# A two-layer graph network: the low part of a node tile split in its own first quad, leftover edge tiles in batches of two

## What was changed

In `project`, `split_lo` of a tile moves from ahead of the fourth quad of the tile ahead into the tile's own first quad, behind `compare`. TensorE waits for the high part ahead of a tile's first quad, and for the low part only ahead of its second. In `setup` and `aggregate`, the leftover count of a half is rounded up to batches of two; a batch does two edge tiles one after the other, and each has a semaphore of its own for its gather. Some semaphores are now shared by both layers.

```diff
@@ setup, vector
+                    nc.vector.tensor_copy(apart_i, apart)
+                    dve.drain()
+                    nc.vector.tensor_scalar(apart_i, apart_i, 2, None, ALU.arith_shift_right)
+                    dve.drain()
+                    nc.vector.tensor_copy(fours, apart_i)
+                    dve.drain()
+                    nc.vector.scalar_tensor_tensor(fours, fours, 4.0, apart, ALU.mult, ALU.is_equal)
+                    dve.drain()
+                    nc.vector.tensor_tensor(fours, fours, upper[0:NW, 0:NW], ALU.mult)
...
-                    nc.vector.tensor_scalar(tl[0:NW, 2:3], tl[0:NW, 2:3], float(-SPAN), 0.0, ALU.add, ALU.max).then_inc(dve_steps, 1)
+                    nc.vector.tensor_scalar(tl[0:NW, 2:3], tl[0:NW, 2:3], float(-SPAN), 0.0, ALU.add, ALU.max)
+                    dve.drain()
+                    nc.vector.tensor_scalar(left_i[0:NW, :], tl[0:NW, 2:3], float(BATCH - 1), None, ALU.add)
+                    dve.drain()
+                    nc.vector.tensor_scalar(left_i[0:NW, :], left_i[0:NW, :], 1, None, ALU.arith_shift_right)
+                    dve.drain()
+                    nc.vector.tensor_copy(tl[0:NW, 2:3], left_i[0:NW, :]).then_inc(dve_steps, 1)
@@ project, vector
-                    def quad(g, par, s, turn, far):
+                    def quad(g, par, s, turn, far, tile=None, slot=0):
                         collect(g, par)
                         compare(g, par, s, turn)
+                        if tile is not None:
+                            split_lo(tile, slot)
                         compare_rest(g, par, s, far)
                         sum_sources(g).then_inc(row_free, 1)
 
                     def tq(g, par, i, s, slot, r, more):
-                        if s == 3 and not (isinstance(i, int) and i == NT - 1):
-                            split_lo(i + 1, 1 - slot)
-                        quad(g, par, s, i, more)
+                        quad(g, par, s, i, more, i if s == 0 else None, slot)
...
-                    split_lo(0, 0)
@@ project, tensor
                         if s == 0:
+                            pe.wait_ge(hi_ready, i + 1)
+                        if s == 1:
                             pe.wait_ge(lo_ready, i + 2)
@@ aggregate
+                        turn = eng.value_load(turn_i[0:1, ds(2 * t + g, 1)], min_val=0, max_val=TE * NT)
                         with eng.If(more > 0):
                             with eng.Fori(0, more) as j:
-                                body(start(lo + SPAN + j), off + j, g)
+                                for m in range(BATCH):
+                                    body(start(lo + SPAN + BATCH * j + m), off * BATCH + BATCH * j + m, turn + j, m, g)
...
-                        gather(gbuf[2 * SLOTS], idx_x).then_inc(got_x, 16)
+                        gather(gbuf[2 * SLOTS], idx_x).then_inc(got_x[par][g][m], 16)
...
-                        pe.wait_ge(got_x, 16 * e + 16)
+                        pe.wait_ge(got_x[par][g][m], 16 * j + 16)
```

More of the change, by code:

```diff
@@ L28 @@
 SLOTS = 5
+BATCH = 2
 TCOL = TE + SPAN + 6
@@ L91, in gnn_kernel @@
         off_i = sb("off_i", [1, NW], I32)
+        turn_i = sb("turn_i", [1, NW], I32)
         any_i = sb("any_i", [1, NT], I32)
@@ L127, in gnn_kernel @@
         row_in = [sem(f"row_in{s}") for s in range(QUAD)]
+        per_tile = [sem("ag_" + m) for m in "aux wone agg_done scaled var inv nb".split()]
         quads = [sem("pr_" + m) for m in "rfree ohS ohT oh2 picked2 pdone".split()]
@@ L215, in setup @@
             itile = arena[:, 4608:4608 + NW]
+            left_i = arena[:, 4484:4485].bitcast(I32)
+            apart_i = arena[0:NW, 4160:4160 + NW].bitcast(I32)
+            apart = arena[0:NW, 11032:11032 + NW]
+            fours = arena[0:NW, 11096:11096 + NW]
             gfwd = arena[:, 4700:4700 + QUAD]
@@ L246, in _ @@
                     pool.iota(node_mid[:, :], [[P, NT]], base=-MID, channel_multiplier=1,
+                              allow_small_or_imprecise_dtypes=True).then_inc(const, 1)
+                    pool.iota(apart, [[1, NW]], base=128, channel_multiplier=-1,
                               allow_small_or_imprecise_dtypes=True).then_inc(const, 1)
@@ L317, in _ @@
                     dve.wait_ge(pe_steps, 2)
-                    dve.wait_ge(const, 9)
+                    dve.wait_ge(const, 10)
+                    nc.vector.tensor_copy(apart_i, apart)
[7 more added lines that the diff above has]
+                    nc.vector.tensor_tensor(fours, fours, upper[0:NW, 0:NW], ALU.mult)
                     nc.vector.tensor_reduce(tmm[0:G, 0:QUAD], ps[2][0:G, :].rearrange("p (a e) -> p a e", a=QUAD), AX.X, ALU.min)
@@ L373, in _ @@
                     dve.wait_ge(pe_steps, 5)
-                    nc.vector.tensor_copy(r2.rearrange("p (b n) -> p b n", b=3)[:, :, 0:NW],
-                                          ps[7][0:1, 0:3 * P].rearrange("p (b n) -> p b n", b=3)[:, :, 0:NW])
+                    nc.vector.tensor_copy(r4.rearrange("p (b n) -> p b n", b=4)[:, :, 0:NW],
+                                          ps[7][0:1, 0:4 * P].rearrange("p (b n) -> p b n", b=4)[:, :, 0:NW])
                     dve.drain()
-                    for b, table in enumerate((lo_i, more_i, off_i)):
-                        nc.vector.tensor_copy(table[:, :], r2[:, b * P:b * P + NW])
-                    nc.vector.tensor_reduce(rows[0:1, 400:400 + NT], r2[:, P:P + NW].rearrange("p (t g) -> p t g", g=2), AX.X, ALU.add)
+                    for b, table in enumerate((lo_i, more_i, off_i, turn_i)):
+                        nc.vector.tensor_copy(table[:, :], r4[:, b * P:b * P + NW])
+                    nc.vector.tensor_reduce(rows[0:1, 450:450 + NT], r2[:, P:P + NW].rearrange("p (t g) -> p t g", g=2), AX.X, ALU.add)
                     dve.drain()
-                    nc.vector.tensor_copy(any_i[:, :], rows[0:1, 400:400 + NT])
+                    nc.vector.tensor_copy(any_i[:, :], rows[0:1, 450:450 + NT])
                     dve.wait_ge(q_in, 64)
@@ L433, in _ @@
                 def _(pe):
-                    pe.wait_ge(const, 9)
+                    pe.wait_ge(const, 10)
                     pe.wait_ge(dve_steps, 1)
@@ L461, in _ @@
                     nc.tensor.matmul(ps[7][0:1, P:P + NW], tl[0:NW, 2:3], ident[0:NW, 0:NW], start=True, stop=True)
-                    nc.tensor.matmul(ps[7][0:1, 2 * P:2 * P + NW], tl[0:NW, 2:3], upper[0:NW, 0:NW], start=True, stop=True).then_inc(pe_steps, 1)
+                    nc.tensor.matmul(ps[7][0:1, 2 * P:2 * P + NW], tl[0:NW, 2:3], upper[0:NW, 0:NW], start=True, stop=True)
+                    nc.tensor.matmul(ps[7][0:1, 3 * P:3 * P + NW], tl[0:NW, 2:3], fours, start=True, stop=True).then_inc(pe_steps, 1)
                     pe.wait_ge(dve_steps, 8)
@@ L1014, in _ @@
                     for g in range(2):
-                        lo = nc.s_assert_within(dve.value_load(lo_i[0:1, g:g + 1], min_val=0, max_val=TE), 0, TE + 1,
+                        lo = nc.s_assert_within(dve.value_load(lo_i[0:1, g:g + 1], min_val=0, max_val=TE), 0, TE + BATCH,
                                                 skip_runtime_bounds_check_because="a half starts in front of an edge tile, or behind the last")
@@ L1256, in aggregate @@
             rows_in = [sem(f"ag{n}_rows{s}") for s in range(1 if first else 2)]
[L1257 to L1260, removed]
+            used, agg_free, epi_done, vec_in = [sem(f"ag{n}_{m}") for m in "used agg_free epi vec".split()]
+            aux_staged, wone_ready, agg_done, scaled, var_ready, inv_ready, nb_ready = per_tile
+            pairs0 = n * NT * SPAN
+            got_x = [[[sem(f"ag{n}_xgot{par}{g}{m}") for m in range(BATCH)] for g in range(2)] for par in range(2)]
             idx_x_ready, aux_x_ready, wone_x_ready, used_x, held_x = [
@@ L1272, in start @@
             def start(k):
-                return nc.s_assert_within(k, 0, TE + 1, skip_runtime_bounds_check_because=
+                return nc.s_assert_within(k, 0, TE + BATCH, skip_runtime_bounds_check_because=
                                           "every half starts in front of an edge tile, or behind the last")
@@ L1310, in gather, with half_x @@
                                                        bounds_check=NPAD - 1, oob_is_err=False)
-                    def half_x(k, e, g):
+                    def half_x(k, e, j, m, par, g):
                         pool.wait_ge(idx_x_ready, e + 1)
                         hold(pool, SLOTS).then_inc(held_x, 1)
-                        gather(gbuf[2 * SLOTS], idx_x).then_inc(got_x, 16)
+                        gather(gbuf[2 * SLOTS], idx_x).then_inc(got_x[par][g][m], 16)
                     def node_tile(t, par, begin=0):
@@ L1324, in node_tile @@
                                 gather(gbuf[2 * (i % SLOTS) + g], idx[par][:, g * SPAN + i:g * SPAN + i + 1]).then_inc(got[i % SLOTS], 16)
-                        leftover(pool, some, t, half_x)
```

(25 more changed lines are left out.)

## The computation

```python
def gat_conv(x, ei, W, a_src, a_dst, bias, heads, out_ch, concat):
    xl = (x @ W).reshape(n, heads, out_ch)
    alpha_src = einsum('nhc,hc->nh', xl, a_src)
    alpha_dst = einsum('nhc,hc->nh', xl, a_dst)
    e = leaky_relu(alpha_src[src] + alpha_dst[dst], 0.2)
    e = exp(e - segment_max(e, dst)[dst])
    alpha = e / (segment_sum(e, dst)[dst] + 1e-16)
    out = segment_sum(xl[src] * alpha[:, :, None], dst)
    ...
h = relu(layernorm(x))
h1 = relu(layer_norm(gat_conv(h, ...W1...), g1, be1)) + (h @ Wr1 + br1)
h2 = layer_norm(gat_conv(h1, ...W2...), g2, be2) + (h1 @ Wr2 + br2)
out = x + h2
```

## Where the time went without the edit

| | |
|---|---|
| median of 3 runs | 2634.54 us |
| profiled execution, its own time | 2634.25 us |
| span of the profile | 2632.5 us |
| busy: PE / DVE / ACT / POOL | 81% / 62% / 17% / 51% |
| first projection | about 248 us, to some 590 us |
| aggregation of layer 1 | about 640 to 1510 us |
| second projection | about 1520 to 1826 us |
| aggregation of layer 2 | about 1850 us to the end |

### Its profile

How to read it: one execution, slowest core, us unless ns; L and a number is a source line. 1 busy time by engine, 2 the same in 40 slices (tenths; PEclk the granted TensorE clock), 3 DMA queues, 4 the chain that set the end, 5 groups by cost and what they waited for, 6 DMA issues and landing times. The chain is left out here.

```text
span 2632.5 us, 56052 instructions
## 1 busy us (share of the span) xinstructions
PE 2137.0 (81%) x16880; PEld 1510.5 (57%) x16881; DVE 1620.0 (62%) x4609; ACT 456.2 (17%) x958; POOL 1344.6 (51%) x1543
## 2 busy tenths in 40 slices
PE   1186989881999999999999298897489888888886
PEld 0186777761666666666666188886245545555454
DVE  6664777776577777776665556666355455554554
ACT  1143111112121112111111211111111111111111
POOL 1620000002788887888776200000488888888885
PEclk9999999995999999999999699998799999999998
DMA  3343445443799999999896445454688888888883
GB/s 111 125 167 129 150 147 149 146 130 105 274 342 333 326 330 340 331 322 325 315 325 215 151 151 156 154 158 128 210 282 274 285 282 283 278 276 284 280 283 117
DMA packets 204596, 603.46 MB, mean 229 GB/s; under 512 B 42715, under 2 KB 50047, under 8 KB 204526
## 3 DMA queue, kind: packets, MB, share of 16 engines
q0 software_dynamic: 112224, 380.95, 42.5%
q1 hardware_dynamic: 92302, 221.68, 25.4%
HBM read 625.17 MB, written 56.14 MB: 259 GB/s over the span
## 5 line engine op out<-in xcount | busy, mean ns | idle before, releaser
L1308 POOL DMA_INDIRECT whi<-xl_d,idx_t x686 | 757.9, 1105 | 162.4 <-issue 158.2
L198 POOL TENSOR_TENSOR spare<-spare 128x1 f32<-128x1 f32 x502 | 138.8, 277 | 841.6 <-DVE idx_t L1019 761.1
L1449 DVE TENSOR_TENSOR arena<-arena 128x256 f32<-128x256 bf16 (+1 forms) x1000 | 274.7, 323 | 374.6 <-PE ps L1659 366.6
L1599 PE MATMUL ps<-whi,arena 128*64 128x384 f32 x1600 | 314.6, 523 | 128.9 <-DMA whi<-xl_d,idx_t 87.0
L1308 POOL DMA_INDIRECT wlo<-xl_d,idx_t x294 | 334.0, 1136 | 79.5 <-issue 78.6
L1594 PE MATMUL ps<-whi,arena 128*64 128x256 f32 x2400 | 286.6, 387 | 38.0 <-DVE arena L1449 35.9
L1621 PE MATMUL ps<-whi,wlo 128*128 128x384 f32 (+1 forms) x1100 | 258.5, 376 | 0.0
L1599 PEld LDWEIGHTS ps<-whi,arena 128*64 128x64 f32 x1600 | 106.8, 141 | 250.0 <-issue 199.5
L1594 PEld LDWEIGHTS ps<-whi,arena 128*64 128x64 f32 x2400 | 161.5, 137 | 135.0 <-issue 66.6
L1621 PEld LDWEIGHTS ps<-whi,wlo 128*128 128x128 f32 x1100 | 195.5, 196 | 55.0 <-issue 46.0
L1594 PE MATMUL ps<-wlo,arena 128*64 128x256 f32 x1608 | 196.7, 385 | 3.5 <-ACT arena L1354 3.5
(11 more groups left out here) (284 smaller groups left out, 3200.1 us busy)
## 6 DMA issues: line engine op xcount, KB each, us to landing
arena<-qrow_d SPq DMA_DIRECT2D x208, 256.0 KB, 3.4
arena<-hT_d SPq DMA_DIRECT2D x50, 384.0 KB, 3.1
arena<-in_x SPq DMA_DIRECT2D x48, 384.0 KB, 5.0
xl_d<-arena SPq DMA_DIRECT2D x50, 256.0 KB, 2.2
arena<-xl_d SPq DMA_DIRECT2D x25, 512.0 KB, 6.7
hT_d<-arena SPq DMA_DIRECT2D x25, 512.0 KB
arena<-hT_d SPq DMA_DIRECT2D x25, 512.0 KB, 3.6
wlo<-hT_d SPq DMA_DIRECT2D x25, 512.0 KB
```

Of the source, the lines that this page charges most:

```text
L198: return pool.tensor_tensor(spare[:, slot:slot + 1], spare[:, 7:8], spare[:, 7:8], ALU.mult)
L1308: return pool.indirect_dma_start(out=buf, out_offset=None, in_=xl_d[n][:, :], in_offset=bass.IndirectOffsetOnAxis(ap=ap, axis=0), bounds_c ...
L1449: last = nc.vector.tensor_tensor(wone[:, i % SLOTS, g, :, :], onehot[par][:, g, i, :].unsqueeze(1).to_broadcast([P, H, HALF]), w_w[par][:, ...
L1599: nc.tensor.matmul(rows_of(agg[par][b], g)[:, 0:CUT], weights[:, 0, :], rows[:, b * CUT:(b + 1) * CUT], start=begin, stop=False, skip_grou ...
```

## Forecast, written ahead of the run

The prediction took TensorE to pace the projections, with VectorE making it wait once a tile. Terms -29 (first projection), -31 (second), +16 (extra half tiles), +3 (setup) gave -41 us: 2594 us, range 2576 to 2614.

## Measured

Run time went down by 1.2%.

| | before | changed |
|---|---|---|
| median of 4 runs | 2631.61 us | 2601.05 us |
| lowest to highest | 2624.47 to 2637.14 | 2597.76 to 2606.20 |
| ratio, 95% interval | | 0.9884 [0.9857, 0.9910] |
| profiled execution: own time, span | 2634.25, 2632.5 us | 2606.20, 2604.5 us |

The kernel is 31 us (1.2%) faster. 2594 us was forecast, with 2576 to 2614 as the range. The two spans differ by 28.0 us, and they show two large movements against each other.

The account below looks back on a forecast made before the run.

Parts of the forecast that it names:

- What bounds the projections: Both projections: TensorE sets the pace, and once a tile VectorE makes it wait, idling 2.42 us for ScalarE's high part (second projection).
- Second projection, -31 us forecast: Subtraction moved behind the first quad's comparisons: that quad grows about 1.2 us against 1.5 us slack; about 31 us back.
- the 33.2 us of waits: Second projection: TensorE's waits for one-hot rows, taken as the whole stage's charge, 33.2 us.
- First projection, -29 us forecast: Same wait, 43.0 us in all; VectorE needs about 12 us a tile against TensorE's 11.7; 29 us back.
- A residue of 8 us of waits: First projection: VectorE ends near its limit, so some 8 us of TensorE's waits stay.
- Setup, +3 us forecast: Setup: a few small operations add about 3 us.
- The extra half tiles, +16 us forecast: Aggregations: batches of two add one needless half tile a layer, a serial chain of 8 us each, 16 together.
- The way to the other side: Projections: longer first quad makes TensorE wait as long later; only extra half tiles remain, about 2654 us; slower by over 0.5%: 0.02.

## Looking back

### Why the prediction was right in its direction and range, and what it mis-sized

**The main cause.** Two things moved the time. In the two projections VectorE no longer stands for the high part, which ScalarE writes late, ahead of comparisons that TensorE needs: with that move alone the kernel took 2565.2 us, ratio 0.974, 67 us less than before. The rest of the change gave back 36 us of that (2601.05 - 2565.22). Each layer has one leftover half tile, so a batch of two does one more for nothing: with batches of one the changed kernel took 2571.3 us, so the extra half tiles cost 29.8 us. The other 6.1 us are those of the longer setup, one more table read in the leftover loop and the other semaphores together; the intervals of those two ratios (0.971 to 0.977 and 0.973 to 0.980) overlap.

**What bounds the projections** was read rightly. The forecast said that TensorE sets the pace and waits once a tile because VectorE idles for the high part. The place of the subtraction as such is not what counts: ahead of the fourth quad's collecting it cost 1.2 us of waiting a tile, behind the same quad's comparisons it costs nothing (second projection 282.3 us, against 282.5 us with the move of the change alone), and ahead of the collecting of the own first quad, where the high part is ready, nothing either (281.9 us). Taken together, these say that the idle time was the cost and the 1.23 us of subtraction was not.

**Second projection, -31 us forecast.** It measured -35.4 us, and -37.8 us in the kernel with the projections alone. The forecast took the 33.2 us of waits for those of the whole stage; they are those behind its start, where TensorE waited another 6.7 us, and waits 7.1 us in the changed kernel. Of the 33.2 us 31.0 went away, as forecast. What was left out is that a wait costs more than the idle time that is counted. Without a wait the next products start 0.02 us after the start of the product that closes a quad, and run beside it; with a wait of 1.19 us they start 1.36 us after it. The kernel before:

```profile
1566.00 0.16 PE L932 MATMUL ps<-zeros 128*128 128x1 bf16 x1
1566.02 0.45 PE L910 MATMUL ps<-src_b,onehotS 128*128 128x25 bf16 x12
...
1568.74 0.16 PE L932 MATMUL ps<-zeros 128*128 128x1 bf16 x1
1570.10 0.46 PE L910 MATMUL ps<-src_b,onehotS 128*128 128x25 bf16 x12 [1.19 <-DVE onehotS L838]
```

So TensorE's busy time in that stage fell too, from 287.7 to 282.3 us for the same 3,388 products. The two together are 36.4 of the 37.1 us by which the time from TensorE's first pick to its last fell (320.6 to 283.5 us).

**First projection, -29 us forecast.** It measured -28.4 us, with the reason that was given: VectorE ends near its limit there. A residue of 8 us of waits was forecast behind the start; 11.0 of the 15.3 us are there. It is not evenly spread. Once in each pass of the loop over two tiles VectorE reads a table (0.67 us in the row below, 7.7 us in 12 times) and then has the subtraction in the same quad, and TensorE is 0.5 us late for the quad behind it, 11 times:

```profile
397.33 0.26 DVE L884 TENSOR_TENSOR mask<-iota,src_hi 128x100 f32<-128x100 f32 x1 [0.67 <-issue]
...
399.64 0.95 DVE L859 TENSOR_TENSOR hTlo<-arena,hThi 128x768 fp32r<-128x768 f32 x1
...
402.91 0.70 PE L934 MATMUL ps<-src_b,onehotS 128*128 128x100 bf16 x12 [0.49 <-DVE onehotS L863]
```

The rest stands in the last quads, behind the last node tile. With the subtraction behind the comparisons of the fourth quad, away from that read, the 11 waits are gone, in one execution: TensorE was busy 25.00 us in each of two stretches of 25 us, against 24.50 and 24.51, and the stage took 301.8 us instead of 312.2.

**Setup, +3 us forecast.** The first comparison started 1.6 us later. Two things are in that. With the projections alone it started 1.9 us earlier than before (249.6 against 251.5 us), as the first tile's subtraction no longer stands ahead of it; with that subtraction left in front, in two kernels, it started at 251.4 and 251.6 us. Against the kernel with the projections alone the setup of the changed one costs 3.5 us, as forecast.

**The extra half tiles, +16 us forecast: this step failed in its size.** The forecast put 8 us on each as a serial chain: index, gather, landing, products of 1.5 us. The chain itself was nearly right: from the close of the first half to the close of the second it is 7.4 us in layer 1 (1269.44 to 1276.81). But against batches of one the node tile with the leftover and the one behind it take 14.4 us longer in each layer, 28.9 us in all, and the medians differ by 29.8 us. The missing term is what the chain does to the next node tile.

GpSimd gathers in the order of its program, the second half's index waits for TensorE to close the first half, and so no row of the next node tile is gathered for 15.59 us in layer 1 (12.91 us in layer 2). The forecast named this and put no price on it. TensorE then waited 3.63 and 6.24 us for the next tile's first rows, where it waited nothing and 0.25 us with batches of one. In layer 1, where most node tiles take the same time in every kernel, the split is plain: 7.5 us in the tile with the leftover, which is the chain, and 7.0 us in the next, which nothing in the forecast's sum stood for.

Within these 14.4 us a lone half is dear. In the kernel before, 8 products of a lone half took 1.94 us, and 16 products of two halves side by side took 1.95 us. The Trainium skill, in "TensorE: Matmul & The Clock Gate", Part 3 on packing small matmuls, says that a matmul which leaves part of the array idle can share it with others that run at the same time; the rows agree, since a lone half costs the time of a pair. In the changed kernel each lone half also ran at the lower clock. After 5.12 us in which TensorE did nothing, the granted clock of the next 11 us was 0.50, which is the 1.2 GHz level, and the 8 products took 3.67 us:

```profile
1261.00:1266.00 5.00, 0.02 (x1) 0.02 (x1) 0.00 (x0) 0.41 (x2) 0.00 (x0) 0.81 0.00 0
1266.00:1277.00 11.00, 7.30 (x19) 3.70 (x20) 6.86 (x14) 0.35 (x2) 5.63 (x5) 0.50 0.03 3
```

The Trainium skill, in "TensorE: Matmul & The Clock Gate", section "Why this matters for your kernels", says that an idle gap between bursts of matmuls brings the half clock back; this trace agrees. By the rows of layer 1 the lower clock behind the first half is an estimated 3 us of the 14.4: the second half's products took 3.65 us, against 1.94 us at the full clock, and the next tile's first 16 took 3.37 us, against 2.12 us with batches of one. No run shows it apart: with TensorE kept busy the halves took 1.94 and 1.91 us, but the filling itself delayed them as much. Where GpSimd does not stand, a lower clock in the one half costs little: with batches of one that half took 3.67 us too, against 2.70 us with the projections alone, and the two node tiles took 2.3 us longer.

Against the kernel before, the stages grew by 19.1 and 19.4 us. What they have beyond 14.4 us is the 2.3 us just named and, for the most part, differences of node tiles that have the same work; single executions of layer 2's aggregation differ by up to 6 us between kernels that have it unchanged (711.2 to 717.3 us).

**The way to the other side**, that VectorE's longer first quad makes TensorE wait as long elsewhere, did not come about: the waits fell from 43.0 us to 15.3 us in the first projection.

**The sum.** Forecast -29 - 31 + 16 + 3 = -41 us. Measured by stage: -28.4 - 35.4 + 38.5 + 1.6 - 4.3 = -28.0 us between the two profiles, 31 us between the medians. By the medians of the kernels between, the forecast's terms measured -67.2 us for the projections (-60 forecast), +29.8 us for the extra half tiles (+16), and +6.1 us for all the rest (+3). That the time came within 7 us of the forecast is partly luck: the 14 us by which the extra half tiles were put too low were half met by the 7 us by which the projections gained more. Without those 7 us it would have been about 2608 us, an estimate, still inside the range of 2576 to 2614 us.

### What to carry to other kernels

Where an engine works ahead of another, put the operation that depends on a third engine behind what the second engine waits for; the place matters by whose result is fresh there, not by its own length. Rounding a rare loop up to batches of two costs a whole turn wherever the count is odd, and where an engine works in the order of its program, the work that stands behind that turn has a price too, which has to be counted besides the turn itself. When two unrelated changes come together, look at the stages one by one: here a gain of 64 us hides a loss of 38 us.

### What the runs showed of the hardware that was not expected

- Eight products of 64 weight columns took as long alone (1.94 us) as sixteen in two halves of the array (1.95 us).
- Gaps of much the same length on TensorE did not end alike, not even in one execution. With the projections alone, 3.54 us of idle time were followed by a leftover half of 2.70 us in layer 1 and by one of 1.50 us, the time at the full clock, in layer 2:

```profile
1257.94 2.70 PE L1595 MATMUL ps<-wlo,arena 128*64 128x256 f32 x8 [3.54 <-ACT arena L1355]
...
2400.90 1.50 PE L1600 MATMUL ps<-wlo,arena 128*64 128x384 f32 x4 [3.54 <-ACT arena L1355]
```

- In layer 1 the half took 1.94 us after 3.50 us of idle time in the kernel before, and 3.33 us after 3.59 us in the changed kernel with one table read less ahead of its leftover loop; the granted clock of the stretch was 1.00 in the one and 0.56 in the other:

```profile
1289.20:1291.00 1.80, 1.77 (x8) 1.12 (x9) 0.00 (x0) 0.00 (x0) 1.50 (x2) 1.00 0.93 323
```

```profile
1261.30:1264.60 3.30, 3.25 (x9) 1.78 (x9) 0.00 (x0) 0.00 (x0) 0.00 (x0) 0.56 0.00 0
```

- One more table read for each of two halves put 1.25 us more of issue ahead of ScalarE's first operation in the leftover loop (2.99 to 4.24 us), about 0.6 us a read.
- A wait of TensorE between two groups of matmuls cost about 0.15 us more than the idle time that was counted for it, since groups that do not wait run into each other (1.36 us between the starts with a wait of 1.19 us, 0.02 us without one).
